# Gates' store and broadcast placed between two units of key moves, with single loads, reordered VectorE stages and ten expert slots in the steps

### What does this kernel compute?

```python
# fast-weight layer, 8 heads of 32; the "sequence" is the 8 rows, the "batch" the 2048 tokens
def rec_step(carry, inp):
    R, h = carry
    zt, kt, vt, bt = inp                       # kt: softmax keys "rk", bt: sigmoid
    q_rec = softmax(h)
    v_old = einsum('bhij,bhj->bhi', R, kt)
    R = R + (bt * (vt - v_old))[..., :, None] * kt[..., None, :]
    h = zt + einsum('bhij,bhj->bhi', R, q_rec)
    return (R, h), h

# mixture of experts: 16 experts, 64 -> 128 -> 64, the best 2 per token
topk_vals, topk_idx = top_k(x @ gate_w + gate_b, 2)
topk_w = softmax(topk_vals)
h = relu(einsum('bsh,ehf->bsef', x, w1) + b1)
expert_out = einsum('bsef,efh->bseh', h, w2) + b2
moe = sum(topk_w[..., None] * take_along_axis(expert_out, topk_idx), axis=2)
```

### Which lines change?

Both DRAM tensors get a layout in which all that a token needs lies together, so one load replaces eight (`raw`) or seven (`rraw`); each store then writes pieces of 512 bytes (gram) or 256 bytes (rgram) in place of 1,024. The sync engine handles rgram unit 0, then the gates' store and the first two chunks of the broadcast, then rgram unit 1 and its load, then the other chunks. VectorE runs the sums of the recurrent keys and two steps of `elu` ahead of `gates`, instead of interleaving the sums and following with `elu`. The steps of the recurrence hold ten expert slots, in place of eight.

```diff
@@ -76,7 +76,7 @@
 
 AHEAD = [one for step in BESIDE for what, i in step for one in fills_of(what, i)]
 
-SLOTS_BESIDE = [2,1,1,1,1,1,1,0]
+SLOTS_BESIDE = [2,2,2,1,1,1,1,0]
 FFN_BEFORE = FFN_SLOTS - sum(SLOTS_BESIDE)
 
 
@@ -173,7 +173,7 @@
 HL = H // 2
 SLOTS = 2 * ROWS
 MOVES = 16 * GROUP * UNITS
-LOADS = 16 * ROWS
+LOADS = 16
 ELU_AT = {2: 1, 6: 2}
 GATE_EXP = 13
 SORTS = 8
@@ -297,7 +297,7 @@
         hT = [sb(f"hT{i}", [F, GROUPS, 512]) for i in range(2)]
 
         gram = exT[:].rearrange("p e g s n -> p (e g s n)").rearrange("p (n j m) -> p n j m", n=GROUP, j=PER_UNIT)
-        gram_rows = nc.dram_tensor("gram_rows", (GRAMS, ROWS, HALF_GRAMS, H * SLOTS), F32, kind="Internal").ap()
+        gram_rows = nc.dram_tensor("gram_rows", (GROUP, HALF_GRAMS, 2, ROWS, H * SLOTS), F32, kind="Internal").ap()
         gram2 = u[:].rearrange("p h s d -> p (h s d)").rearrange("p (n j m) -> p n j m", n=GROUP, j=PER_UNIT)
 
         def moved(t, n):
@@ -306,7 +306,7 @@
         rkT = zprod[:].rearrange("p h s d -> p (h s d)").rearrange("p (c g s n) -> p c g s n", c=2, g=GRAMS, s=ROWS)
         rbounce = [some.rearrange("p (n j m) -> p n j m", n=GROUP, j=R_UNIT) for some in (
             hs[:].rearrange("p s h d -> p (s h d)"), prod[:].rearrange("p h s d -> p (h s d)")[:, 0:2 * ROWS * P])]
-        rgram_rows = nc.dram_tensor("rgram_rows", (GRAMS, ROWS, HALF_GRAMS, H * ROWS), F32, kind="Internal").ap()
+        rgram_rows = nc.dram_tensor("rgram_rows", (GROUP, HALF_GRAMS, 2, ROWS, H * ROWS), F32, kind="Internal").ap()
 
         def bounce(t, unit):
             return gram2 if is_first(t) and unit % 2 else gram
@@ -470,45 +470,55 @@
                     sp.wait_ge(gram_copied, 2 * (t * UNITS + u) + 2)
                     sp.wait_ge(ring_taken, fill(t - 1, "gram", 2 * u + 1) + 1)
                     for n in range(GROUP):
-                        sp.dma_start(gram_rows[2 * n:2 * n + 2, :, PER_UNIT * u:PER_UNIT * (u + 1), :].rearrange(
-                            "a s j m -> (a s) (j m)"), bounce(t, u)[n::GROUP, n].rearrange("p j m -> p (j m)")
+                        sp.dma_start(gram_rows[n, PER_UNIT * u:PER_UNIT * (u + 1)].rearrange("j a s m -> (a s) j m"),
+                                     bounce(t, u)[n::GROUP, n]
                             ).then_inc(first_moved if is_first(t) and u % 2 else gram_moved, 16)
                 sp.wait_ge(gram_moved, moved(t, MOVES))
                 if is_first(t):
                     sp.wait_ge(first_moved, MOVES // 2)
                 wait(sp, v_did["dots"], t * STEPS["dots"])
-                for i in range(ROWS):
-                    sp.dma_start(raw[:, i].rearrange("p h s -> p (h s)"), gram_rows[:, i]).then_inc(raw_loaded, 16)
-
-            def move_rgrams(t):
-
-                for u in range(R_UNITS):
+                sp.dma_start(raw[:].rearrange("p i h s -> p (i h s)"), gram_rows.rearrange("n j a s m -> (n j a) (s m)")
+                             ).then_inc(raw_loaded, 16)
+
+            def move_rgrams(t, units):
+
+                for u in units:
                     sp.wait_ge(rgram_copied, 2 * (t * R_UNITS + u) + 2)
                     sp.wait_ge(ring_taken, fill(t, "rgram", 2 * u + 1) + 1)
                     for n in range(GROUP):
-                        sp.dma_start(rgram_rows[2 * n:2 * n + 2, :, R_UNIT * u:R_UNIT * (u + 1), :].rearrange(
-                            "a s j m -> (a s) (j m)"), rbounce[u][n::GROUP, n].rearrange("p j m -> p (j m)")
+                        sp.dma_start(rgram_rows[n, R_UNIT * u:R_UNIT * (u + 1)].rearrange("j a s m -> (a s) j m"),
+                                     rbounce[u][n::GROUP, n]
                             ).then_inc(rgram_moved, 16)
+
+            def load_rraw(t):
                 sp.wait_ge(rgram_moved, (t + 1) * 16 * GROUP * R_UNITS)
-                for i in range(ROWS - 1):
-                    sp.dma_start(rraw[:, i].rearrange("p h s -> p (h s)"), rgram_rows[:, i]).then_inc(rraw_loaded, 16)
-
-            def gate_rows(t):
-
+                sp.dma_start(rraw[:].rearrange("p i h s -> p (i h s)"),
+                             rgram_rows.rearrange("n j a s m -> (n j a) (s m)")[:, 0:(ROWS - 1) * H * ROWS]
+                             ).then_inc(rraw_loaded, 16)
+
+            def gate_rows(t, chunks):
+
+                for c in chunks:
+                    if c == 0:
+                        store_gates(t)
+                    gate_piece(t, c)
+
+            def store_gates(t):
                 sp.wait_ge(ring_taken, fill(t + 1, "gT") + 1)
                 wait(sp, gx_ready, t * E)
                 sp.dma_start(g_rows, gT[:]).then_inc(g_stored, 16)
                 sp.wait_ge(g_stored, t * 16 + 16)
+
+            def gate_piece(t, c):
                 of_t = g_rows.rearrange("(e a q) p -> a e (q p)", e=E, a=GROUPS)
-                for c in range(CHUNKS):
-                    slot = c % GB_SLOTS
-
-                    if c >= GB_SLOTS or not is_first(t):
-                        sp.wait_ge(gx_ready, t * E + CHUNK * (c - GB_SLOTS + 1))
-                    for a in range(GROUPS):
-                        sp.dma_start(gb[slot][a * D:(a + 1) * D],
-                                     of_t[a:a + 1, c * CHUNK:(c + 1) * CHUNK, :].broadcast_to([D, CHUNK, 512])
-                                     ).then_inc(gb_loaded[slot], 16)
+                slot = c % GB_SLOTS
+
+                if c >= GB_SLOTS or not is_first(t):
+                    sp.wait_ge(gx_ready, t * E + CHUNK * (c - GB_SLOTS + 1))
+                for a in range(GROUPS):
+                    sp.dma_start(gb[slot][a * D:(a + 1) * D],
+                                 of_t[a:a + 1, c * CHUNK:(c + 1) * CHUNK, :].broadcast_to([D, CHUNK, 512])
+                                 ).then_inc(gb_loaded[slot], 16)
 
             def store(t):
 
@@ -516,12 +526,18 @@
                 sp.dma_start(out[:, bass.ds(t * P, P), :].rearrange("b p d -> p b d"), of_tile(t)).then_inc(out_stored, 16)
 
             move_grams(0)
-            move_rgrams(0)
+            move_rgrams(0, range(R_UNITS))
+            load_rraw(0)
             for t in range(NT + 1):
                 if 0 < t < NT:
-                    move_rgrams(t)
+                    move_rgrams(t, [0])
                 if t > 0:
-                    gate_rows(t - 1)
+                    gate_rows(t - 1, range(GB_SLOTS))
+                if 0 < t < NT:
+                    move_rgrams(t, [1])
+                    load_rraw(t)
+                if t > 0:
+                    gate_rows(t - 1, range(GB_SLOTS, CHUNKS))
                 if t < NT - 1:
                     move_grams(t + 1)
                 if t > 1:
@@ -853,7 +869,7 @@
 
                 a = stage("rdots", t)
 
-                dve.wait_ge(rraw_loaded, (t + 1) * 16 * (ROWS - 1))
+                dve.wait_ge(rraw_loaded, (t + 1) * 16)
                 for i in range(ROWS - 1):
                     a.did(V.tensor_tensor(rdots[:, :, i, i + 1:], rraw[:, i, :, i + 1:], nrb[:, :, i + 1:], ALU.mult))
                     yield
@@ -1078,10 +1094,9 @@
                     run(mixing)
                     weave(back(t - 1), changes, 1)
                     run(changes)
-                    summing = rk_sum(t)
-                    weave(gates(t - 1), summing, 1)
-                    run(summing)
+                    run(rk_sum(t))
                     run(islice(keys, 2))
+                    run(gates(t - 1))
                 run(chain(init(t), front(t + 2) if ahead else (), keys, r_dot(t), r_delta(t)))
                 halves = rec(t, 0), rec(t, 1)
 
@@ -1242,7 +1257,7 @@
                     for c in range(2):
                         at = (2 * j + c) * SLOTS * GROUP
                         for a in range(2):
-                            gg = a * HALF_GRAMS + PER_UNIT * u + j
+                            gg = 2 * (PER_UNIT * u + j) + a
                             for hl in range(HL):
                                 rows = slice(hl * DH, (hl + 1) * DH)
                                 mm = T_.matmul(banks[hl][a * D:(a + 1) * D, at:at + SLOTS * GROUP],
@@ -1284,7 +1299,7 @@
                     for c in range(2):
                         at = (2 * j + c) * ROWS * GROUP
                         for a in range(2):
-                            gg = a * HALF_GRAMS + R_UNIT * u + j
+                            gg = 2 * (R_UNIT * u + j) + a
                             for hl in range(HL):
                                 rows = slice(hl * DH, (hl + 1) * DH)
                                 some = rkT[rows, c, gg].rearrange("k s n -> k (s n)")
```

### What does the profiler show before the change?

How to read it: one execution, slowest core, us unless ns; L and a number is a source line. 1 busy time by engine, 2 the same in 40 slices (tenths; PEclk the granted TensorE clock), 3 DMA queues, 4 the chain that set the end, 5 groups by cost and what they waited for, 6 DMA issues and landing times.

```text
span 2693.8 us, 46394 instructions
## 1 busy us (share of the span) xinstructions
PE 1948.9 (72%) x18098; PEld 1226.3 (46%) x18098; DVE 1963.9 (73%) x4543; ACT 998.5 (37%) x2112; POOL 346.6 (13%) x261
## 2 busy tenths in 40 slices
PE   6855759677685959587685958587786958596675
PEld 4632635436262635445262635445362625345251
DVE  3749877859595977858595967858595968858581
ACT  2532234334333434343343334343343434343212
POOL 0000002030202002030202011030202011030303
PEclk8955869788796969798796969798896969798887
DMA  3000011020202111020202011120202011120202
GB/s 77 1 3 21 17 33 48 16 69 17 72 21 64 29 40 40 21 67 18 71 20 70 23 41 44 27 58 18 71 19 71 21 48 41 29 53 17 73 1 71
DMA packets 125387, 105.18 MB, mean 39 GB/s; under 512 B 59118, under 2 KB 92175, under 8 KB 124945
## 3 DMA queue, kind: packets, MB, share of 16 engines
q1 hardware_dynamic: 125170, 102.22, 14.9%
HBM read 84.31 MB, written 17.83 MB: 38 GB/s over the span
## 4 chain that ended last, share of the span: by engine, by line
PE 37%; DVE 33%; SPq 11%; ACT 7%; DMA 7%; issue 4%; POOL 1%; DVEq 0%; POOLq 0%; ACTq 0%
PE l_pair L1393 9%; PE h_ps L1346 7%; PE y_ps L1407 7%; SPq L489 5%; DVE prod L935 5%; PE ring_ps L1185 4%; DVE qd L939 4%; SPq L473 3%; DMA gb<-g_rows 3%; DVE prod L954 3%; SPq L494 2%; DVE zprod L915 2%; DMA gram_rows<-exT 2%; POOL gx L548 1%; DVE rk L831 1%
## 5 line engine op out<-in xcount | busy, mean ns | idle before, releaser
L548 POOL TENSOR_TENSOR gx<-xT,gb 128x512 f32<-128x512 f32 x256 | 345.9, 1354 | 2327.8 <-DMA gb<-g_rows 1789.2
L1393 PE MATMUL l_pair<-gx,w 64*128 64x512 f32 x1024 | 320.8, 702 | 235.2 <-POOL gx L548 192.1
L915 DVE TENSOR_TENSOR zprod<-dots,u 128x128 f32<-128x128 f32 (+7 forms) x256 | 189.7, 782 | 369.7 <-PE h_ps L1346 368.2
L1656 ACT ACTIVATE hT<-l_pair 128x1024 f32<-128x1024 f32 x256 | 263.8, 1030 | 421.7 <-PE l_pair L1393 421.7
L1346 PE MATMUL h_ps<-prod,ident 128*128 128x128 f32 x2304 | 297.5, 285 | 75.0 <-DVE prod L954 75.0
L1346 PEld LDWEIGHTS h_ps<-prod,ident 128*128 128x128 f32 x2304 | 276.2, 197 | 97.8 <-DVE prod L954 90.6
L1346 PE MATMUL h_ps<-zprod,ident 128*128 128x128 f32 x2304 | 293.2, 282 | 12.3 <-DVE zprod L915 11.3
L1346 PEld LDWEIGHTS h_ps<-zprod,ident 128*128 128x128 f32 x2304 | 269.0, 193 | 63.3 <-issue 45.3
L935 DVE TENSOR_TENSOR prod<-rk,eh 128x384 f32<-128x384 f32 (+6 forms) x224 | 268.3, 1239 | 33.0 <-ACT eh L1710 33.0
L1407 PE MATMUL y_ps<-hT,w 128*64 128x512 f32 x1024 | 289.6, 645 | 0.1
L1393 PEld LDWEIGHTS l_pair<-gx,w 64*128 64x128 f32 x1024 | 88.5, 202 | 397.8 <-POOL gx L548 226.6
(11 more groups left out here) (214 smaller groups left out, 3061.7 us busy)
## 6 DMA issues: line engine op xcount, KB each, us to landing
gb<-g_rows SPq DMA_DIRECT2D x256, 256.0 KB, 3.9
raw<-gram_rows SPq DMA_DIRECT2D x128, 64.0 KB, 2.3
gram_rows<-exT SPq DMA_DIRECT2D x496, 16.0 KB, 1.8
out_h<-h_all SPq DMA_DIRECT2D x16, 256.0 KB, 2.8
rraw<-rgram_rows SPq DMA_DIRECT2D x112, 32.0 KB, 2.2
rgram_rows<-hs SPq DMA_DIRECT2D x128, 16.0 KB, 1.8
rgram_rows<-prod SPq DMA_DIRECT2D x128, 16.0 KB, 1.8
kqT<-in_dft SPq DMA_DIRECT2D x1, 1536.0 KB
```

What stands on the lines that cost most here:

```text
L548: pool.tensor_tensor(gx[e % 2][:], xT[:], gb[slot][:, e % CHUNK, :], ALU.mult).then_inc(gx_ready, 1)
L915: a.did(V.tensor_tensor(zprod[:, hh, 0:m, :], dots[:, hh, 0:m, ROWS + i].unsqueeze(3).broadcast_to([P, HH, m, DH]), u[:, hh, 0:m, :], ALU. ...
L1393: mm = T_.matmul(l1_ps[a], w1[rows, e, :], gx[e % 2][rows, :], start=True, stop=True)
L1656: S.activation(hT[e % 2][:], l1_pair[:], ACT.Relu).then_inc(hT_ready, 1)
```

### How long did it take before?

| what | value |
|---|---|
| median of three runs | 2686.0 us (2680.61 to 2687.36) |
| the profiled execution, its time and its span | 2695.91 us, 2693.8 us |
| mean granted TensorE clock | 0.823 of full speed |
| busy share: TensorE, VectorE, ScalarE, GpSimd | 72%, 73%, 37%, 13% |
| share of the chain that ended last: TensorE, VectorE, sync queue, ScalarE, DMA | 37%, 33%, 11%, 7%, 7% |
| one tile in the middle (experts' first matmul, 1301.50 to 1450.98 us) | 149.5 us |
| issue to landing, median: gb, raw, rraw, gram and rgram stores | 3.9, 2.3, 2.2, 1.8 us |

### What did the forecast say?

The prediction took the sync queue to hold the experts' start in a middle tile. Fifteen tiles at 9.5 us make 142 us, less some stalls about 136, so 2550 us, between 2505 and 2615.

### What happened to the run time?

New time over old: 0.9404, so faster.

The changed kernel takes 2526.0 us (median of four runs, 2516.54 to 2529.28) against 2684.89 us for the kernel before, a ratio of 0.9404 with a 95% interval of 0.9375 to 0.9433. Its profiled execution took 2529.28 us with a span of 2527.5 us; the mean granted TensorE clock is 0.844, against 0.823. TensorE's busy time fell only from 1948.9 to 1938.9 us, so the higher mean clock can explain no more than some 10 us of the gain.

What follows compares the result with a forecast made beforehand.

Steps and rivals of the forecast that it cites:

- The main cause: Sync queue in a middle tile: gT's store, complete at 1433.40, issued only at 1442.78 behind sixteen moves, landing and seven loads.
- GpSimd's first chunk 6.7 us behind gT: Start of the experts: store 1.8, broadcast issue 0.6 and broadcast 4.3 us after gT, so GpSimd has its chunk at 1440.1.
- First experts 9.5 us earlier: Middle tile: the experts' matmuls start near 1441.5 instead of 1450.98, 9.5 us earlier in each of fifteen tiles.
- The prediction's allowance for stalls: Third broadcast, able to start only behind the rraw load: up to 2 us; with some stalls, 142 us became about 136.
- the gain would be kept into the recurrence: TensorE, on the chain from the experts on, enters the recurrence near 1461 instead of 1475.05, with two slots fewer ahead.
- A later rraw is hidden: Second eight moves end near 1443, rraw is loaded at 1448 to 1449 against rdots' start at 1445.14; VectorE has room.
- Key sums ahead of the gates give little: VectorE's order: the sums fill an idle VectorE, but gT waits for ScalarE's copies of the products; little gain, no size given.
- two slots moved into steps where TensorE is the limit move work rather than remove it: Recurrence steps: two more expert slots there were claimed to move TensorE's work, not remove it; no gain counted.
- The way in which it would have ended slower: Smaller store pieces cost issue by piece, 1.9 us instead of 0.62, giving about 2780 us; chance of slower 0.05.

### Why was the prediction right, and where it was short?

**The main cause.** The experts' start hung on the gates' store, which stood in the sync engine's program behind sixteen moves, their landing and seven loads that it does not need. The store followed gT by 9.38 us before and by 0.02 us after. With the new order alone, and everything else as before, the kernel took 2555.28 us against 2689.75: 134 of the 160 us (0.0596 of 2684.89) that the whole change wins. The prediction had 142 us for this, less some stalls 136.

**GpSimd's first chunk 6.7 us behind gT** (store 1.8, issue 0.6, broadcast 4.3): in a middle tile it came 6.47 us behind it (1368.65 - 1362.18).

**First experts 9.5 us earlier.** By the means of fifteen tiles they start 8.2 us behind gT, against 17.8 before, so 9.6 us earlier. In single tiles it is less: where GpSimd's first product ran beside VectorE it took 2.32 us in place of 1.27, a term that the prediction did not have, and the experts started 8.85 us behind gT. The prediction's allowance for stalls was meant for the third broadcast, which GpSimd waits for in none of these tiles of the changed kernel. That the gain would be kept into the recurrence was right as well. TensorE is on the chain from the first experts to the recurrence in both kernels, and enters it 27.7 us behind gT against 41.9: 14.2 us sooner, two slots included, where the prediction had 14 (1461 in place of 1475).

**A later rraw is hidden.** VectorE was forecast to start on the loaded products 3 to 4 us later. Behind gT it started 13.13 us, against 11.74 before, with a wait of 1.61 us for the load; but VectorE had the first products of the recurrence begun at 1381.78, and TensorE came to sum them at 1390.06, 8.3 us later. The single load is what keeps the third broadcast in time: with seven loads in the new order GpSimd waited 4.59 us for it, though TensorE lost at most 0.5 us a tile by that. The new layouts with single loads, in the old order, won 52 us, because the loads stood ahead of the store. In the new order nothing can be measured of them in the total: the kernel took 2555.28 us without them, and 2554.2 us with them, the new VectorE order and eight slots.

**Key sums ahead of the gates give little.** They give nothing: with VectorE's old order the kernel took 2524.43 us, a ratio of 0.9391 (0.9368 to 0.9415) against 0.9404. gT comes behind ScalarE's copies in both orders.

**The step that was short:** "two slots moved into steps where TensorE is the limit move work rather than remove it". The prediction took this for zero; with the eight slots of before, the changed kernel took 2554.2 us, ratio 0.9502, so the slots carry 26 us, all of the 24 that lay between the forecast (2550) and the result (2526); the order's 134 us came out as the forecast's 136. TensorE is the limit in the steps up to the first unit of key products (the gram unit in the third step): with only the slot ahead of that unit moved the kernel took 2555.89 us, because the recurrence started 2.3 us sooner and lasted 2.4 us longer. Behind the unit, with eight slots, ScalarE's copies waited 4.71 us for the landing of the unit's stores, so a slot there is nearly free: with that one alone moved the kernel took 2529.08 us, because the recurrence started 2.6 us sooner and lasted only 0.9 us longer. Part of the 26 us falls into the last tile, whose steps hold nothing else for TensorE: in the profiled executions the end behind the last key maximum took 230.7 us with eight slots and 224.9 with ten.

**The way in which it would have ended slower**, an issue cost by piece, is refuted: with the new layouts and single loads alone, eight moves in 256-byte pieces took 5.00 us, against 4.96 us in 1,024-byte pieces before. The 2780 us that the prediction gave for this case stood there without its sum. "DMA: Bandwidth & Descriptors" of the Trainium skill, section Specifications, gives 512 bytes as the least for full rate, with a read-modify-write below. No run here shows a cost of it: with layouts and loads alone the median landing of these stores stayed at 1.8 us. It is 2.4 us for the second eight after the whole change, and 2.5 us with the new order and the old 1,024-byte pieces, so it is the new order, which puts the broadcasts ahead of them, and not the pieces that lengthen it.

### What carries over to other kernels?

A queue that issues transfers in program order makes each of them wait for all that stands ahead: look for the transfer whose data were ready long before its issue (here 9.38 us), and put it where its data become ready, if what it delays has room. When work is moved along an engine's program, ask of each new place what limits it there; the same slot was worth some 25 us behind a wait for stores and nothing ahead of it. Gains on one path don't add: the shorter queue (new layouts and single loads) gave 52 us alone, and nothing measurable beyond the order.

### What did the runs show of the hardware?

GpSimd and VectorE slow each other. Nothing in the change touches the instructions themselves, yet GpSimd's products went from a mean of 1354 to 1454 ns, and VectorE's busy time from 1963.9 to 2034.4 us for the same 4543 instructions. Single instructions of the kernel after show it, GpSimd's first product at 1368.65 beside VectorE's operation on two SBUF inputs at 1368.63:

```profile
1368.65 2.32 POOL L564 TENSOR_TENSOR gx<-xT,gb 128x512 f32<-128x512 f32 x1 [84.17 <-DMA gb<-g_rows]
```

```profile
1368.63 1.23 DVE L787 SCALAR_TENSOR_TENSOR kqT<-exT,kqT 128x1024 f32<-128x1024 f32 x1
...
1372.16 1.54 DVE L790 TENSOR_TENSOR last_kq<-kqT 128x256 f32<-128x256 f32 x1
```

A product takes 1.27 us where it is undisturbed (in the same tile, below), and the operation that writes `last_kq` took 0.59 us in the kernel before, ahead of GpSimd's first product:

```profile
1380.05 1.27 POOL L564 TENSOR_TENSOR gx<-xT,gb 128x512 f32<-128x512 f32 x1 [2.33 <-PE l_pair L1408]
```

```profile
1444.51 0.59 DVE L774 TENSOR_TENSOR last_kq<-kqT 128x256 f32<-128x256 f32 x1
```

 "GPSIMD Engine Reference" of the Trainium skill, section Specifications, states that the two engines share their SBUF interfaces, with contention for VectorE instructions with two SBUF inputs; the trace agrees, with 2.32 against 1.27 us. Which order of VectorE's work would cost least here is open: only two were tried, and they took the same time.
